# A count build by windows of 32 target nodes in four PSUM places, with the lane one-hots and the row gathers on GpSimd

## The diff under test

Windows become 32 targets wide (WD), four to a block (QS), so there are 100 of them and a key one-hot is 800 wide; the sums use four PSUM places of 1024 columns. The lane one-hots are made by GpSimd, for the first EACH * 24 turns straight from the table with an unrolled loop that puts one row gather ahead of every eight turns and lets it land before the next; later turns go through a loop that first copies three columns into `lanes_now`. ScalarE waits for each block's gathered row instead of all 25. The tables hold 1023 tiles instead of 768, and TensorE reads the starts of the windows into registers 20 at a time. Declarations and renamed semaphores are left out.

```diff
@@ -47,7 +47,8 @@
 HID = 512
 HC = HID // P
 AE = 33
-WD = 64
+WD = 32
+QS = P // WD
 NW = NP // WD
 KEYS = NB * WD
 LAYERS = 3
@@ -62,9 +63,11 @@
 U_SCALE = float(np.sqrt(np.float32(1.0 / N)))
 CB = 512
 NCB = -(-NP // CB)
-LT = 768
+LT = 1023
 LC = 512
+KR = NP // 2
 TW = 3
+EACH = 8
 TC = 4
 EC = 9
 ET = 3
@@ -80,6 +83,7 @@
 MM3 = 4 * NB + 2 * NCB
 EARLY = 2 * GB
 CALLS = 5
+RL = 20
 
 T = -(-E // P)
 EP = P * T
...
@@ -197,7 +201,7 @@
         upto = sbb("upto", [P, P], F32)
         window_ends = sbb("window_ends", [P, 2], F32)
         lane = sbb("lane", [P, 1], F32)
-        key_row = sbb("key_row", [P, KEYS], F16)
+        key_row = sbb("key_row", [P, KR], F16)
         lane_row = sbb("lane_row", [P, P], F16)
         node = sbb("node", [P, 2, NB], F32)
         zeros = sbb("zeros", [P, 512], BF16)
@@ -232,6 +236,7 @@
         onehot_key = sbb("onehot_key", [P, TW, KEYS], BF16)
         onehot_lane = sbb("onehot_lane", [P, TW, P], BF16)
         part_now = [sbb(f"part_now{i}", [P, NB * P], BF16) for i in range(2)]
+        lanes_now = sbb("lanes_now", [P, TW], F32)
         sums = sbb("sums", [P, NW], F32)
         most = sbb("most", [P, 2], F32)
         dst_pt = sbb("dst_pt", [P, T], I32)
...
@@ -604,7 +609,8 @@
 
             pool.sem_inc(s_tile, TW)
             pool.sem_inc(s_count, 1)
-            pool.sem_inc(s_part1, 2)
+            pool.sem_inc(s_part1, QS)
+            pool.sem_inc(s_lane_oh, 1)
             pool.sem_inc(s_store0, 16)
             pool.sem_inc(s_store1, 16)
             pool.sem_inc(s_ef_mm, 3 * ET)
...
@@ -656,11 +662,38 @@
                            allow_small_or_imprecise_dtypes=True)
             nc.gpsimd.memset(carry_t[:, 0, 0:1], -MARK)
             nc.gpsimd.memset(carry_t[:, 1, 0:1], MARK).then_inc(s_const, 1)
+            def lanes_of(i, tile, at):
+                for j in range(TW):
+                    pool.wait_ge(s_tile, TW * i + (j + 1))
+                    if tile is lanes_now:
+                        pool.sem_inc(s_past, 1)
+                    nc.gpsimd.tensor_scalar(onehot_lane[:, j, :], lane_row[:], tile[:, at + j:at + j + 1], None,
+                                            ALU.is_equal).then_inc(s_lane_oh, 1)
+
+            def later_lanes(i):
+                at = (TW * i).with_bounds(min_val=0, max_val=LT - TW)
+                pool.wait_ge(s_lane_oh, TW * i + 1)
+                pool.sem_inc(s_past, 1)
+                nc.gpsimd.tensor_copy(lanes_now[:], lane_at[:, ds(at, TW)]).then_inc(s_lanes_now, 1)
+                pool.wait_ge(s_lanes_now, i - (EACH * (NB - 1) - 1))
+                pool.sem_inc(s_past, 1)
+                lanes_of(i, lanes_now, 0)
+
             pool.wait_ge(s_row_idx, 1)
+            pool.wait_ge(s_ranges, 1)
+            turns = pool.value_load(ranges[0:1, NW:NW + 1], min_val=2 * NW, max_val=LT // TW)
+            pool.wait_ge(s_tables, 2)
             for b in range(NB):
+                if b:
+                    pool.wait_ge(s_row_dst, 16 * b)
                 nc.gpsimd.indirect_dma_start(
                     row_dst[:, b, :], None, ins["in_dst_pt"],
                     bass.IndirectOffsetOnAxis(ap=row_idx[:, b:b + 1], axis=0)).then_inc(s_row_dst, 16)
+                if b + 1 < NB:
+                    for i in range(EACH * b, EACH * b + EACH):
+                        lanes_of(i, lane_at, TW * i)
+            with pool.Fori(EACH * (NB - 1), turns) as i:
+                later_lanes(i)
 
             pool.wait_ge(s_most, 1)
             nc.gpsimd.partition_all_reduce(most[:, 1:2], most[:, 0:1], P, RMAX).then_inc(s_flag, 1)
@@ -783,10 +816,10 @@
             V.tensor_copy(ranges[:, 1:NW + 1], bank(1)[:, P:P + NW]).then_inc(s_ranges, 1)
 
             V.tensor_copy(last_now[:, 0:1], dst_pt[:, T - 1:T])
-            step(V.tensor_scalar(last_now[:, 1:2], dst_pt[:, T - 1:T], -float(KEYS), None, ALU.add))
+            step(V.tensor_scalar(last_now[:, 1:2], dst_pt[:, T - 1:T], -float(KR), None, ALU.add))
             dve.wait_ge(s_const, 5)
             for k in range(2):
-                ins_ = V.tensor_scalar(row_below[:, k * KEYS:(k + 1) * KEYS], key_row[:], last_now[:, k:k + 1], None,
+                ins_ = V.tensor_scalar(row_below[:, k * KR:(k + 1) * KR], key_row[:], last_now[:, k:k + 1], None,
                                        ALU.is_ge)
             ins_.then_inc(s_row_below, 1)
             dve.wait_ge(s_ranges, 1)
@@ -800,8 +833,7 @@
                 for j in range(TW):
                     at = (TW * i + j).with_bounds(min_val=0, max_val=LT - 1)
                     dve.wait_ge(s_tile, TW * i + (j + 1))
-                    V.tensor_scalar(onehot_lane[:, j, :], lane_row[:], lane_at[:, ds(at, 1)], None, ALU.is_equal)
-                    V.tensor_scalar(onehot_key[:, j, :], key_row[:], key_at[:, ds(at, 1)], None,
+                    V.tensor_scalar(onehot_key[:, j, :], key_row[:, 0:KEYS], key_at[:, ds(at, 1)], None,
                                     ALU.is_equal).then_inc(s_oh, 1)
 
             dve.wait_ge(s_count, NB + 1)
@@ -1399,28 +1431,29 @@
             act.wait_ge(s_keys, 4)
             A.copy(key_at[:, LC:LT], bank(5)[:, 0:LT - LC])
             A.copy(lane_at[:, LC:LT], bank(7)[:, 0:LT - LC]).then_inc(s_tables, 1)
-            act.wait_ge(s_row_dst, 16 * NB)
             act.wait_ge(s_const, 6)
 
             def half(tile, h):
-                return tile[:].rearrange("p (k h d) -> p k h d", h=2, d=WD)[:, :, h, :]
+                return tile[:].rearrange("p (k h d) -> p k h d", h=QS, d=WD)[:, :, h, :]
 
             with act.Fori(0, NB) as b:
-                for h in range(2):
-                    now = psum[:, 2048 * h:2048 * h + KEYS].rearrange("p (k d) -> p k d", d=WD)
+                for h in range(QS):
+                    now = psum[:, 1024 * h:1024 * h + KEYS].rearrange("p (k d) -> p k d", d=WD)
                     act.wait_ge(s_prime, 1)
-                    act.wait_ge(s_win, 2 * b + (h + 1))
+                    act.wait_ge(s_win, QS * b + (h + 1))
                     if h == 0:
                         act.wait_ge(s_store0, 16 * b + 16)
                     act.wait_ge(s_prime, 1)
                     A.activation(half(part_now[0], h), now, ACT.Copy,
-                                 accum_out=sums[:, ds(2 * b + h, 1)]).then_inc(s_part0, 1)
-                    act.wait_ge(s_minus, 2 * b + (h + 1))
+                                 accum_out=sums[:, ds(QS * b + h, 1)]).then_inc(s_part0, 1)
+                    act.wait_ge(s_minus, QS * b + (h + 1))
                     if h == 0:
                         act.wait_ge(s_store1, 16 * b + 16)
                     act.wait_ge(s_prime, 1)
                     A.copy(half(part_now[1], h), now).then_inc(s_part1, 1)
                     if h == 0:
+                        act.wait_ge(s_prime, 1)
+                        act.wait_ge(s_row_dst, 16 * b + 16)
                         act.wait_ge(s_prime, 1)
                         act.wait_ge(s_count, b + 1)
                         rows = row_dst[:, ds(b, 1), :].rearrange("p a t -> p (a t)")
@@ -1428,9 +1461,9 @@
                             last = A.activation(below[:, k, :], rows, ACT.Relu, bias=node[:, k, ds(b, 1)], scale=-1.0,
                                                 accum_out=above[:, k, ds(b, 1)])
                         last.then_inc(s_count, 1)
-                act.wait_ge(s_part0, 2 * b + 2)
+                act.wait_ge(s_part0, QS * b + QS)
                 act.dma_start(at_part[0][ds(b, 1)].rearrange("a p n -> (a p) n"), part_now[0][:]).then_inc(s_store0, 16)
-                act.wait_ge(s_part1, 2 * b + 4)
+                act.wait_ge(s_part1, QS * b + 2 * QS)
                 act.dma_start(at_part[1][ds(b, 1)].rearrange("a p n -> (a p) n"), part_now[1][:]).then_inc(s_store1, 16)
 
             def split(n, source, at, groups=None, between=None):
@@ -1750,11 +1783,19 @@
                 mm = T_.matmul(bank(0)[:, b:b + 1], row_below[:, b * P:(b + 1) * P], one16[:], start=True, stop=True)
             mm.then_inc(s_row_count, 1)
             tables(1, LC, LT)
-            regs = [pe.alloc_register(f"start_{w}") for w in range(NW + 1)]
+            regs = {}
+
+            def read_starts(lo):
+                now = range(lo, min(NW + 1, lo + RL))
+                for w in now:
+                    if w >= 2 * RL:
+                        nc.free_register(regs[w - 2 * RL])
+                    regs[w] = pe.alloc_register(f"start_{w}")
+                pe.load([regs[w] for w in now], ranges[0:1, now.start:now.stop])
+
             pe.wait_ge(s_ranges, 1)
-            for lo in range(0, NW + 1, 26):
-                part = slice(lo, min(NW + 1, lo + 26))
-                pe.load(regs[part], ranges[0:1, part])
+            read_starts(0)
+            read_starts(RL)
             pe.wait_ge(s_tables, 2)
             pe.wait_ge(s_row_idx, 1)
 
@@ -1763,33 +1804,36 @@
             def tiles(m, h, start):
                 for j in range(TW):
                     pe.wait_ge(s_prime, 1)
```

(29 more changed lines are left out.)

## What the kernel has to compute

```python
def _L0_gnn_ref(x, edge_index, W1, b1, W2, b2):        # two GCN layers, symmetric normalization, self-loops
    h = jax.nn.relu(gcn_conv(x, edge_index, W1, b1))
    return jax.nn.relu(gcn_conv(h, edge_index, W2, b2))

def _L1_gnn_ref(x, edge_index, edge_attr, epsilon, We, be, ...):
    edge_feat = jax.nn.relu(edge_attr @ We + be)
    agg = jax.ops.segment_sum(x[src] + edge_feat, dst, num_segments=x.shape[0])
    h = (1.0 + epsilon) * x + agg
    h = jax.nn.relu(_batchnorm(h @ W1 + b1, g1, beta1))
    return jax.nn.relu(_batchnorm(h @ W2 + b2, g2, beta2))

def _L2_gnn_ref(x, src_idx, dst_idx, W1, b1, W2, b2):  # two layers of (segment_sum(h[src], dst) + h) / (deg + 1) @ W + b
    ...

def _L3_gnn_ref(feat, src, dst, ...):                  # three layers: max, min, std and var of messages for each target
    ...

# 3125 nodes x 128 features, 50000 edges; dst = 3125 * u**2 for uniform u, and the edges come sorted by dst
x = _layernorm(x + _L0_gnn_ref(x, edge_index, ...))
x = _layernorm(x + _L1_gnn_ref(x, edge_index, edge_attr_32, ...))
x = _layernorm(x + _L2_gnn_ref(x, src, dst, ...))
x = _layernorm(x + _L3_gnn_ref(x, src, dst, ...))
```

## Baseline

| what | us |
|---|---|
| median of 3 runs (lowest to highest) | 3108.17 (3107.96 to 3112.82) |
| profiled execution, its own time | 3108.74 |
| profiled execution, its span | 3106.9 |
| build: first to last one-hot product (L1768) | 33.4 to 436.8 |
| key one-hots, VectorE L804, x492 | 310.4 busy |
| lane one-hots, VectorE L803, x492 | 123.3 busy |
| first part, ScalarE L1416, x50 | 75.0 busy |
| second part, ScalarE L1422, x50 | 1.49 each |
| row counting, ScalarE L1428, x50 (two for a block) | 30.6 busy, 0.616 each |
| row gathers, GpSimd L661, x25 | 26.7 busy |

### Profiler output for the unedited kernel

One profiled execution on the slowest core, in us unless ns is written; L12 is line 12 of the kernel. 1 busy time (PEld: TensorE's weight loads), 2 busy tenths in 40 slices (PEclk: granted clock), 3 DMA queues, 4 the chain that ended last, 5 costly groups with the idle time before them and its releaser, 6 DMA issues.

```text
span 3106.9 us, 48402 instructions
## 1 busy us (share of the span) xinstructions
PE 2314.4 (74%) x11965; PEld 1333.0 (43%) x11965; DVE 2017.3 (65%) x6348; ACT 768.9 (25%) x1597; POOL 1291.8 (42%) x1342
## 2 busy tenths in 40 slices
PE   7999869999896999756666777665568676665582
PEld 3444435675464656433333444333334433333351
DVE  7999766647535345665565786656567865555676
ACT  0245652252113112200000152111112611111122
POOL 4000000000300000777777527777775277777741
PEclk9999989999898999877777888777778887777796
DMA  4123348626652544655555316555553165555521
GB/s 136 64 105 124 132 152 252 236 74 231 219 178 88 188 172 171 208 190 197 195 200 190 116 62 215 199 200 194 191 198 99 66 230 196 196 199 198 190 80 42
DMA packets 151739, 510.46 MB, mean 164 GB/s; under 512 B 32178, under 2 KB 51664, under 8 KB 150720
## 3 DMA queue, kind: packets, MB, share of 16 engines
q1 hardware_dynamic: 94254, 348.26, 31.8%
q0 software_dynamic: 43536, 93.43, 10.8%
q10 hardware_dynamic: 13826, 67.12, 5.4%
HBM read 278.56 MB, written 230.13 MB: 164 GB/s over the span
## 4 chain that ended last, share of the span: by engine, by line
PE 32%; DVE 18%; issue 16%; POOL 15%; DMA 12%; ACT 5%; DVEq 2%; ACTq 0%; POOLq 0%; SPq 0%
POOL rows_g L688 15%; PE psum L1834 13%; DMA rows_g<-a_dram,idx_now 10%; PE psum L1768 8%; DVE run L1231 3%; DVE run L875 2%; DVE run L1228 2%; PE psum L2088 2%; DMA at_part<-part_now 1%; PE psum L1866 1%; PE psum L1777 1%; PE psum L2065 1%; PE psum L1924 1%; DVE hs L1277 1%; ACT hs L1442 1%
## 5 line engine op out<-in xcount | busy, mean ns | idle before, releaser
L688 POOL DMA_INDIRECT rows_g<-a_dram,idx_now x1173 | 1135.3, 968 | 813.6 <-DMA a_dram<-g 457.2
L1834 PE MATMUL psum<-hs,slab 128*128 128x384 bf16 x6600 | 1173.1, 339 | 52.5 <-DVE hs L857 46.4
L1834 PEld LDWEIGHTS psum<-hs,slab 128*128 128x128 bf16 x6600 | 672.8, 102 | 570.9 <-issue 181.9
L1228 DVE SCALAR_TENSOR_TENSOR run<-run,mask_pt,rows_g 128x128 f32<-128x128 f32 x1170 | 406.4, 347 | 503.8 <-DMA rows_g<-a_dram,idx_now 482.7
L1231 DVE SCALAR_TENSOR_TENSOR run<-run,mask_pt,rows_g 128x128 f32<-128x128 f32 x1170 | 404.1, 345 | 0.0
L2025 PE MATMUL psum<-identity,std_now 128*128 128x128 f32 x75 | 33.8, 450 | 469.6 <-ACT std_now L1654 469.6
L1768 PE MATMUL psum<-onehot_key,onehot_lane 128*128 128x512 bf16 (+1 forms) x1968 | 350.8, 335 | 9.0 <-issue 7.6
L804 DVE TENSOR_SCALAR onehot_key<-key_row,key_at 128x1600 bf16<-128x1600 f16 x492 | 310.4, 631 | 0.0
L1651 ACT ACT_TABLE_LOAD x48 | 61.6, 1283 | 717.7 <-DVE var_tmp L1192 717.7
L1768 PEld LDWEIGHTS psum<-onehot_key,onehot_lane 128*128 128x128 bf16 x1968 | 157.0, 98 | 186.0 <-DVE onehot_key L804 21.5
L2025 PEld LDWEIGHTS psum<-identity,std_now 128*128 128x128 f32 x75 | 13.3, 177 | 495.5 <-ACT std_now L1654 495.1
(11 more groups left out here) (338 smaller groups left out, 2744.2 us busy)
## 6 DMA issues: line engine op xcount, KB each, us to landing
slab<-at_part SPq DMA_DIRECT2D x200, 800.0 KB, 5.3
scan_dram<-run SPq DMA_DIRECT2D x291, 512.0 KB, 2.8
at_part<-part_now ACTq DMA_DIRECT2D x50, 800.0 KB, 4.0
sums_dram<-run ACTq DMA_DIRECT2D x43, 576.0 KB, 5.2
rows_g<-a_dram,idx_now POOLq DMA_INDIRECT x1173
rows_g<-in_attr SPq DMA_DIRECT2D x43, 148.5 KB
a_dram<-g SPq DMA_DIRECT2D x15, 320.0 KB, 2.6
agg<-sel_dram SPq DMA_DIRECT2D x3, 1600.0 KB, 8.4
```

The costliest lines, as they stand in the source:

```text
L688: nc.gpsimd.indirect_dma_start(rows_g[:, slot, j, :], None, a_dram, bass.IndirectOffsetOnAxis(ap=idx_now[:, slot, j:j + 1], axis=0)).then_ ...
L1228: V.scalar_tensor_tensor(at[:, 0:D], before[:, 0:D], mark, rows, ALU.add, ALU.max).then_inc(s_run, 1)
L1834: T_.matmul(ps[:, 0:3 * D], counts[:, k * P:(k + 1) * P], hs[:, k, at:at + 3, :].rearrange("p s f -> p (s f)"), start=(k == 0), stop=False ...
```

## Forecast, written ahead of the run

ScalarE and its stores were to bound the build's end: 343 + 50 us made 393 us, 10 us under 403 us; GpSimd's 24 us turned that into 14 us more, 3122 us, range 3090 to 3170.

## On the chip

Change in run time: +5.7%.

The changed kernel takes 3283.4 us (median of 4 runs, 3280.28 to 3293.88) against 3108.07 us for the kernel before (4 runs): a ratio of 1.0571, 95% interval 1.0557 to 1.0586. It is 175 us slower. The profiled execution is its slowest run, 3293.88 us with a span of 3292.1 us, 10 us over the median.

What follows compares the result with a forecast made beforehand.

Steps and rivals of the forecast that it cites:

- 24 us for GpSimd: Build, blocks' tiles: GpSimd lane one-hots make a tile 0.45 us instead of 0.36, adding 24 us, most of it not hidden.
- 10 us for the rest: Build without GpSimd's delay: 393 us, 10 us under the 403 us of before.
- 0.29 us from a GpSimd select: GpSimd's lane one-hot in the build: sized by a similar operation taking 293 ns for 128 elements.
- its own 0.09 us: Build, each tile: GpSimd's lane one-hots, with gathers between and VectorE beside, bring it to 0.45 us instead of 0.36.
- The rival: Build one-hots: GpSimd and VectorE take turns, 0.34 + 0.29 us a tile, build 460 us, kernel about 3165 us; chance a quarter.
- read-subtract-copy order: Build's end: ScalarE reads a window's sum, TensorE subtracts it, ScalarE copies the rest; extra PSUM places don't loosen this.
- a block of four windows at about 15 us: ScalarE and stores in the build: four read-subtract-copy rounds, row counting and store, against 11.8 us for two windows.
- about 230 turns: TensorE's build loop: 164 turns become about 230, as 100 windows each take at least two turns.
- 393 us for the build without GpSimd's delay: Whole build: 23 blocks (343 us) and the crowded first two (50 us), against 403 us before.
- 50 us for the crowded first two blocks: Start of the build: 44 turns of the first two blocks take 50 us.

## Afterwards

### Why the prediction was wrong

The prediction had the kernel slower by 14 us, at 3122 us in a range of 3090 to 3170; it became slower by 175 us. The direction was right, on a thin margin: 24 us for GpSimd less 10 us for the rest, slower with a chance of 0.54. The size was not.

**The main cause: GpSimd's lane one-hot takes 0.60 us by itself and 0.74 to 0.76 us beside VectorE, and with 696 of them GpSimd sets the pace of most of the build.** They fill 511 us of the 590 us of the changed build; gathers and small copies bring GpSimd to 547 us. Behind 200 us the stores of finished blocks stand in the chain beside them. With only the lane one-hots put back on VectorE, and the windows of 32 kept, the kernel took 3128.45 us instead of 3283.4: they cost 155 of the 175 us.

**The step that failed: the size of that operation.** The prediction took 0.29 us from a GpSimd select, which fills a pattern over 128 elements in 293 ns, and let GpSimd bring a tile to 0.45 us, 0.09 us more than without it; it put 24 us for that into its sum. Even by its own 0.09 us, the some 560 tiles behind the first two blocks would make about 50 us, and it says nothing of where half of that would hide. Measured were 0.60 us for the operation and 0.74 us for a tile. A nearer row stood in the profile before, GpSimd's additions of two tiles in the kernel's second half, as its groups by shape show:

```profile
L712 POOL TENSOR_TENSOR agg<-agg,x 128x512 f32<-128x512 f32 x18 | 22.8, 1269 | 129.3 <-DVE agg L1337 129.3
...
L712 POOL TENSOR_TENSOR agg<-agg,x 128x128 f32<-128x128 f32 x3 | 1.4, 453 | 0.9 <-DVE agg L1337 0.9
```

That is 2.1 ns for an element, (1269 - 453) / 384, and 0.18 us fixed. The lane one-hot, made for 32 lanes instead of 128, took 350 ns at the shortest instead of 592: 2.5 ns for an element and 0.27 us fixed. By the 453 ns of that row, GpSimd would have needed 315 us for 696 one-hots; by 0.60 us it needs 418 us before any gather, more than the whole build before, 403 us. VectorE makes the same one-hot in a record of 0.25 us. The Trainium skill, "GPSIMD Engine Reference", section "Key points", calls VectorE about twice as fast for elementwise work; these records, 0.60 against 0.25 us, are 2.4 to 1.

**What VectorE adds: foreseen as a rival, right in kind and not in form.** The rival let the two engines' one-hots exclude each other, at 0.34 + 0.29 us a tile; its 3165 us fell short too, as it stood on the same 0.29 us. With VectorE's key one-hots cut to 32 columns, GpSimd's took 0.60 us each and the kernel 3209.5 us (one run): VectorE's wide operations beside GpSimd's are worth about 74 us. From there to the 3128.45 us with VectorE making both one-hots it is another 81 us, the price of the operation's own length on GpSimd; that share is a difference of two runs that differ in both one-hots. The mean excess of GpSimd's operation over 0.60 us grows with VectorE's: none beside operations of 0.30 us, 0.16 us beside 0.48 us, 0.32 us beside 0.68 us, the last with 1600 columns. All of a VectorE operation on top would be over 1 us a tile, and 0.74 us was measured. The Trainium skill, "SBUF — State Buffer", section "Who interferes with whom", has GpSimd and VectorE in its 2-port modes exclude each other, the later one blocked for the whole of the other's instruction: the direction agrees, but here only about what exceeds 0.3 us of VectorE's record came on top. That a shared port is the means of it, no run here shows.

**The windows: near, and a little short.** The prediction said that four places don't loosen the read-subtract-copy order, sized a block of four windows at about 15 us in ScalarE and its stores, and had about 230 turns. There are 232 turns. With VectorE making the lane one-hots, ScalarE's first reads still waited 65.8 us for stores, and a block behind the first two took 15.9 us on the mean (15.1 to 19.6, first read to first read); the number of places was not varied by itself. Its 393 us for the build without GpSimd's delay had 50 us for the crowded first two blocks, at under 0.4 us a tile; a run at that pace was not made. At 0.50 us a tile, with both one-hots on VectorE, these two took 66 us, the build 431 us, and the kernel 20 us more than before (ratio 1.0066, 1.005 to 1.0083): with both one-hots on VectorE, narrow windows lose a little here.

**The two parts together cost more than each alone.** GpSimd's one-hots with windows of 64 made 3204.82 us (one run), 96 us more than before; the narrow windows with VectorE's one-hots 20 us; both 175 us. The narrow windows raise the tiles from 492 to 696, and each tile is one more one-hot on the engine that sets the pace: 511 us of them against 438 us with windows of 64, though each is shorter.

### What to carry to other kernels

Before work moves to an idle engine, size it there by an operation that reads and computes the same way, with a fixed and an element part from two shapes, and multiply by the count after the change; if that alone exceeds the stage, nothing else of the change matters. GpSimd's being idle says nothing of its speed. And where a tiling rounds up, as with at least two turns for a window, halving the window raises the count of everything that is paid by the tile.

### What the runs showed of the hardware

GpSimd's compare of 128 f16 elements with a scalar of each partition, into bf16, takes 0.60 us, and 0.35 us at the shortest for 32 elements. Its small gathers took 1.15 us on the mean in the changed kernel, 1.04 us with VectorE's key one-hots cut to 32 columns and 1.38 us with 1600 columns. The width beside them does not settle it: with the 800 columns kept they took 1.04 us when VectorE made the lane one-hots, and again when GpSimd made 32 lanes of 128, and in the kernel before 1.07 us beside 1600 columns. Why is open. VectorE lost less: its 800-column one-hot took 477 ns on the mean beside GpSimd's and 423 ns with GpSimd only gathering.
